# Causal attention scores on TensorE: one 128-row product per head split into two accumulating 64-row products

## The edit

Each head's six products no longer fill one 128-row stack column. The first three and the last three lie in two columns, both in the same 64-row half of the partitions (lower for even heads, upper for odd ones), the three rows for the maxima behind the last three products. A head's score is two matmuls of 48 and 51 rows that accumulate in its bank. The second half of a head is issued, and then the first half of the next head, in the other half of the array. The first half is now what waits for the bank, so this wait comes one head earlier in the order, and the first half of a step's first head is issued before PV of the step ahead of it. The zeroing of rows between the products goes, two of four copies into the second stack too, and the first pass of layer 1's first group uses 48 rows instead of 125.

```diff
@@ attend, TensorE
+                def half_score(q, half):
+
+                    s, j = q // GH, q % GH
+                    n, g, c, kt = plan.steps[s]
+                    sq, sk = stacks[g % 2]
+                    off, rows, own = plan.offset(s), ROWS[half][j % 2], half * GH // 2 + j // 2
+                    if half == 0 and q >= SCORE_BANKS:
+                        pe.wait_ge(S["exped"], q - SCORE_BANKS + 1)
+                    if half and kt == 0 and j == 0:
+                        pe.wait_ge(S[f"rows{n}"], 16 * PARTS)
+                        if g:
+                            pe.wait_ge(S["between"], 16 * 2)
+                    ins = pe.matmul(ps[:, SCORE + q % SCORE_BANKS, off:CH],
+                                    sk[rows, kt // TPC, own, (kt % TPC) * P:(kt % TPC + 1) * P],
+                                    sq[rows, c, own, off:CH], start=(half == 0), stop=(half == 1), skip_group_check=True)
+                    if half:
+                        ins.then_inc(S["scores_kq"], 1)
...
-                    if kt == 0:
-                        pe.wait_ge(S[f"rows{n}"], 16 * PARTS)
-                        if g:
-                            pe.wait_ge(S["between"], 16 * 4)
                     for j in range(GH):
                         if j in (1, 3):
                             for m in slots[at[j // 2]:at[j // 2 + 1]]:
                                 first_pass(m)
-                        q = GH * s + j
-                        if q >= SCORE_BANKS:
-                            pe.wait_ge(S["exped"], q - SCORE_BANKS + 1)
-                        pe.matmul(ps[:, SCORE + q % SCORE_BANKS, off:CH],
-                                  sk[:, kt // TPC, j, (kt % TPC) * P:(kt % TPC + 1) * P],
-                                  sq[:, c, j, off:CH], start=True, stop=True, skip_group_check=True)\
-                            .then_inc(S["scores_kq"], 1)
+                        half_score(GH * s + j, 1)
+                        if GH * s + j + 1 < GH * len(plan.steps):
+                            half_score(GH * s + j + 1, 0)
                     if s >= PV_LAG:
                         pv(s - PV_LAG)
                     for m in slots[at[2]:]:
@@ attend, rows for the maxima
-                                sp.dma_start(stacks[g % 2][0][MAX_ROW + i:MAX_ROW + i + 1, c, :, :],
+                                sp.dma_start(stacks[g % 2][0][MAX_ROW + i::HALF, c, GH // 2:GH, :],
@@ project, VectorE
-                for r0, r1 in BETWEEN:
-                    dve.memset(stacks[0][r1 - 32:r1, first:, :, :], 0.0).then_inc(S["cleared"], 1)
```

More of the change, by code:

```diff
@@ L66 @@
 HALF = P // 2
[L67 to L70, removed]
+MAX_ROW = FIRST_PRODUCTS * D
+ROWS = [[slice(odd * HALF, odd * HALF + MAX_ROW + extra) for odd in range(2)] for extra in (0, PARTS)]
 LAT = 64
@@ L138, in __init__ @@
         self.per_group, self.first_chunk = len(chunks), chunks[0][0]
-        self.whole_items = len(chunks) if tile0 else 0
         self.items = [(g, c, first) for g in range(NG) for c, first in (chunks if g % 2 == 0 else reversed(chunks))]
@@ L383, in project @@
     S = Stage(nc, k["pool"], "x_in0 x_in1 x_in2 x_in3 consts wlin tan chain valid_in zeroed masks "
-              "w_in tables ones mm ev_act ev_dve raw v high rest mid low stacked cleared")
+              "w_in tables ones mm ev_act ev_dve raw v high rest mid low stacked")
     rot = layer == 1
@@ L454, in _ @@
                     sp.wait_ge(S[part], NCH)
-                sp.wait_ge(S["cleared"], 2)
                 sp.wait_ge(S["ones"], 3)
@@ L626, in _ @@
                                  .to_broadcast([P, NT, H, 1])).then_inc(S["ones"], 1)
-                for i, (r0, r1) in enumerate(BETWEEN):
-                    pool.wait_ge(S["ones"], i + 1)
+                for odd in range(2):
+                    r1 = (odd + 1) * HALF
+                    pool.wait_ge(S["ones"], odd + 1)
                     pool.memset(stacks[1][r1 - 32:r1, :, :, :].bitcast(F32), TWO_ONES).then_inc(S["ones"], 1)
@@ L675, in attend @@
         wide_mask, unread = sb("wide_mask", [P, CH], BF16), sb("masked_scores", [P, 2, CH])
-        chunk_max = sb("chunk_max", [P, 2, GH, TPC, NCH])
+        chunk_max = sb("chunk_max", [P, 2, 2, GH // 2, TPC, NCH])
         neg_max = sb("neg_max", [P, 2, GH * TPC])
@@ L685, in _ @@
                 sp.dma_start(wo[:, :, :], wo_in.rearrange("(t p) n -> p t n", p=P)).then_inc(S["w_in"], 16)
[L686 to L690, removed]
+                for odd in range(2):
+                    own = slice(odd * HALF + MAX_ROW, odd * HALF + MAX_ROW + PARTS)
+                    sp.dma_start(stacks[1][1][own, :, :, :], stacks[0][1][own, :, :, :]).then_inc(S["between"], 16)
                 def rows_after(s):
@@ L755, in first_pass @@
                         at = (j // 2) * width if masked else 0
-                        rows = slice(0, MAX_ROW) if n < plan.whole_items else FIRST_ROWS[j % 2]
-                        ins = pe.matmul(banks[j % 2][:, at:at + width], sq[rows, c, j, i * P:(i + 1) * P],
-                                        sk[rows, cc, j, 0:width], start=True, stop=not masked, skip_group_check=True)
+                        rows, own = ROWS[0][j % 2], j // 2
+                        ins = pe.matmul(banks[j % 2][:, at:at + width], sq[rows, c, own, i * P:(i + 1) * P],
+                                        sk[rows, cc, own, 0:width], start=True, stop=not masked, skip_group_check=True)
                         if masked and j % 2:
@@ L780, in pv @@
                     ins.then_inc(S["pv_done"], 1)
+                def half_score(q, half):
[14 more added lines that the diff above has]
+                        ins.then_inc(S["scores_kq"], 1)
                 for m in plan.steps_slots(-1):
                     first_pass(m)
-                for s, (n, g, c, kt) in enumerate(plan.steps):
-                    sq, sk = stacks[g % 2]
-                    off = plan.offset(s)
+                half_score(0, 0)
+                for s in range(len(plan.steps)):
                     slots = plan.steps_slots(s)
                     at = [(len(slots) * i + 2) // 3 for i in range(4)]
-                    if kt == 0:
-                        pe.wait_ge(S[f"rows{n}"], 16 * PARTS)
-                        if g:
-                            pe.wait_ge(S["between"], 16 * 4)
                     for j in range(GH):
@@ L841, in _ @@
                 for i in range(2):
-                    dve.memset(chunk_max[:, i, :, :, :], 0.0).then_inc(S["mask_in"], 1)
+                    dve.memset(chunk_max[:, i, :, :, :, :], 0.0).then_inc(S["mask_in"], 1)
                 dve.wait_ge(S["mask_in"], 4)
@@ L861, in read_bank @@
                     if j0 == "all":
-                        dve.tensor_reduce(chunk_max[:, n % 2, :, i, cc].rearrange("p (h o) -> p o h", o=2),
+                        dve.tensor_reduce(chunk_max[:, n % 2, :, :, i, cc],
                                           banks[:, :, 0:2 * width].rearrange("p o (h n) -> p o h n", h=2), AX.X,
@@ L872, in read_bank @@
                                 scale=1.0, scalar=-3e38, op0=ALU.add, op1=ALU.max,
-                                accum_out=chunk_max[:, n % 2, j0 + odd, i, cc:cc + 1])
+                                accum_out=chunk_max[:, n % 2, odd, j0 // 2, i, cc:cc + 1])
                         ins.then_inc(S["bank_read"], 1)
                     else:
-                        dve.tensor_reduce(chunk_max[:, n % 2, j0:j0 + 2, i, cc], banks, AX.X, ALU.max)\
+                        dve.tensor_reduce(chunk_max[:, n % 2, :, j0 // 2, i, cc], banks, AX.X, ALU.max)\
                             .then_inc(S["bank_read"], 1)
@@ L879, in read_bank @@
                         dve.wait_ge(S["bank_read"], m + 1)
-                        dve.tensor_reduce(neg_max[:, n % 2, :], chunk_max[:, n % 2, :, :, 0:c + 1]
-                                          .rearrange("p h i c -> p (h i) c"), AX.X, ALU.max,
+                        dve.tensor_reduce(neg_max[:, n % 2, :], chunk_max[:, n % 2, :, :, :, 0:c + 1]
+                                          .rearrange("p o h i c -> p (o h i) c"), AX.X, ALU.max,
                                           negate=True).then_inc(S["max_out"], 1)
@@ L928, in load_stack @@
         s, keys = d // 2, d % 2
-        row, part, r0 = SLOT_ROWS[j % 2][s], (Q_PART, K_PART)[keys][s], 64 * keys
+        row, own = j % 2 * HALF + s % FIRST_PRODUCTS * D, s // FIRST_PRODUCTS * GH // 2 + j // 2
+        part, r0 = (Q_PART, K_PART)[keys][s], 64 * keys
         c0 = 0 if keys else first
-        eng.dma_start(stack[keys][row:row + D, c0:, j, :], parts[r0 + j * D:r0 + (j + 1) * D, g, part, c0 * CH:])\
+        eng.dma_start(stack[keys][row:row + D, c0:, own, :], parts[r0 + j * D:r0 + (j + 1) * D, g, part, c0 * CH:])\
             .then_inc(done, 16)
```

## The computation

```python
dot = jnp.einsum('bqhd,bkhd->bhqk', q, k)
dot = jnp.where(causal[None, None], dot, -jnp.inf)
attn = jax.nn.softmax(dot, axis=-1)
out = jnp.einsum('bhqk,bkhd->bqhd', attn, v).reshape(b, t, h * d)
return out @ Wo
```

## Baseline

| what | value |
|---|---|
| device time, median of 3 (us) | 1306.46 (1304.57 to 1365.32) |
| the profiled execution's time / its span (us) | 1309.07 / 1307.8 |
| busy: PE, DVE, ACT (us) | 1124.6, 882.3, 728.5 |
| 200 to 300 us (layer 0 attention): PE, DVE, ACT busy (us), ACT instructions | 94.29, 84.06, 71.61, 147 |
| 300 to 400 us (the same) | 96.34, 85.92, 74.80, 163 |
| 400 to 500 us (the same) | 95.43, 62.59, 78.61, 163 |
| 800 to 900 us (layer 1 attention) | 92.35, 78.70, 68.00, 170 |
| score matmuls L800, busy (us), mean (ns), count | 298.4, 343, 1025 |
| first-pass matmuls L757 | 200.6, 379, 992 |
| exponentials L830 | 496.1, 514, 1088 |
| first-pass maxima L876, mean (ns), count | 1219, 320 |
| a step 256 queries wide, at 302.33 us: its exponentials start at 302.71 and four take (us) | 1.41 |

### Profiler output for the unedited kernel

One profiled execution on the slowest core, in us unless ns is written; L12 is line 12 of the kernel. 1 busy time (PEld: TensorE's weight loads), 2 busy tenths in 40 slices (PEclk: granted clock), 3 DMA queues, 4 the chain that ended last, 5 costly groups with the idle time before them and its releaser, 6 DMA issues. The chain is left out here.

```text
span 1307.8 us, 19461 instructions; the slowest of 8 cores (1295.6 to 1307.8 us)
## 1 busy us (share of the span) xinstructions
PE 1124.6 (86%) x6471; PEld 478.6 (37%) x6534; DVE 882.3 (67%) x1751; ACT 728.5 (56%) x1633; POOL 243.5 (19%) x253
## 2 busy tenths in 40 slices
PE   7878899999999998786977897989973798879987
PEld 3512222223222223674342221322222355655556
DVE  5689988888887652896579884888312576237733
ACT  4416677777777776514532676667861356225631
POOL 4300000002000011023840000100011442223311
PEclk9959999999999999877987999989996799999999
DMA  4434003201300000301131203030004100320000
GB/s 112 90 48 85 4 1 59 41 2 27 72 1 2 1 2 1 103 1 65 38 67 30 45 8 67 2 67 8 1 2 127 51 2 13 101 69 1 7 16 21
DMA packets 55742, 47.57 MB, mean 36 GB/s; under 512 B 20364, under 2 KB 51680, under 8 KB 55264
## 3 DMA queue, kind: packets, MB, share of 16 engines
q1 hardware_dynamic: 55642, 46.32, 15.7%
HBM read 20.24 MB, written 0.66 MB: 16 GB/s over the span
## 5 line engine op out<-in xcount | busy, mean ns | idle before, releaser
L830 ACT ACTIVATE probs<-banks 128x512 f32<-128x512 f32 (+3 forms) x1088 | 496.1, 514 | 253.4 <-PE banks L800 219.6
L876 DVE TENSOR_REDUCE chunk_max<-banks 128x2 f32<-128x1024 f32 x320 | 376.9, 1219 | 73.9 <-PE banks L757 72.5
L800 PE MATMUL banks<-stack_q,stack_k 128*128 128x512 bf16 (+3 forms) x1025 | 298.4, 343 | 14.3 <-ACT probs L830 11.9
L757 PE MATMUL banks<-stack_k,stack_q 64*128 64x512 bf16 (+5 forms) x992 | 200.6, 379 | 51.8 <-DVE chunk_max L876 20.1
L777 PE MATMUL banks<-probs,values 128*17 128x512 f32 (+3 forms) x2176 | 241.3, 516 | 2.4 <-ACT probs L830 1.8
L721 POOL TENSOR_SCALAR_AFFINE_SELECT probs<-probs 128x512 f32<-128x512 f32 x88 | 56.3, 640 | 719.1 <-ACT probs L830 719.1
L800 PEld LDWEIGHTS banks<-stack_q,stack_k 128*128 128x128 bf16 x1088 | 87.4, 97 | 278.1 <-ACT probs L830 188.3
L870 DVE CUSTOM_DVE_ANT_0 masked_scores<-banks,wide_mask 128x384 f32<-128x384 f32 x192 | 112.0, 621 | 31.1 <-PE banks L757 25.0
L757 PEld LDWEIGHTS banks<-stack_k,stack_q 64*128 64x128 bf16 (+1 forms) x992 | 49.5, 94 | 203.9 <-issue 82.7
L1477 PE MATMUL banks<-wqkv,hT 128*128 128x512 f32 x132 | 70.3, 678 | 2.0 <-issue 1.7
L1608 ACT ACTIVATE probs_l<-probs_l,nmax 128x256 f32<-128x256 f32 x80 | 40.1, 505 | 50.1 <-DVE nmax L1732 50.1
(11 more groups left out here) (191 smaller groups left out, 1289.9 us busy)
## 6 DMA issues: line engine op xcount, KB each, us to landing
stack_k<-parts SPq DMA_DIRECT2D x192, 64.0 KB, 2.3
stack_q<-parts SPq DMA_DIRECT2D x96, 64.0 KB, 2.3
stack_q<-parts SPq DMA_DIRECT2D x96, 32.0 KB, 2.0
wqkv<-in_L_ffn_wqkv SPq DMA_DIRECT2D x6, 512.0 KB, 16.8
w<-in_L_ffn_w SPq DMA_DIRECT2D x8, 320.0 KB, 3.5
x_tok<-in_L_attn_x SPq DMA_DIRECT2D x4, 512.0 KB, 8.1
rope<-in_c_rope SPq DMA_DIRECT2D x1, 2048.0 KB, 8.1
xpos<-in_c_xpos SPq DMA_DIRECT2D x2, 768.0 KB, 5.4
```

Source lines behind the costliest of these rows:

```text
L757: ins = pe.matmul(banks[j % 2][:, at:at + width], sq[rows, c, j, i * P:(i + 1) * P], sk[rows, cc, j, 0:width], start=True, stop=not masked ...
L800: pe.matmul(ps[:, SCORE + q % SCORE_BANKS, off:CH], sk[:, kt // TPC, j, (kt % TPC) * P:(kt % TPC + 1) * P], sq[:, c, j, off:CH], start=Tru ...
L830: act.activation(probs[:, s % PROBS, j, off:CH], ps[:, SCORE + q % SCORE_BANKS, off:CH], ACT.Exp)\
L876: dve.tensor_reduce(chunk_max[:, n % 2, j0:j0 + 2, i, cc], banks, AX.X, ALU.max)\
```

## Timing with the edit

Run time went up by 5.1%.

The change makes the kernel slower: 1372.36 us against 1305.51 us, ratio 1.0506 with a 95% interval of 1.0467 to 1.0544. Both times are medians over all executions, and the ratio leaves disturbed ones out.

A forecast was written before the change was run, and what follows sets the result against it. TensorE was taken to bound both attentions, with the moved wait's loop set against its saving. Layer 0 plus 2 us or so and layer 1 plus 14 summed to plus 16, giving 1322 us, range 1275 to 1350.

The forecast's parts named there:

- TensorE's columns and tilings: Both attentions: successive 64-row pairs cost only their columns; up to four tiling changes of 0.1 us saved per step, some 80 us.
- The chain of a full step: Attention steps: loop of score, two exponentials, semaphore, half score, PV to next score takes 2.92 us; before 2.8 or less.
- The strongest way to the other side: Both attentions: shorter loop or early exponentials leave VectorE's 2.5 us as limit; half the 80 us comes through, 1266 us.
- The sum over the steps: Both attentions: layer 0 plus 2 us or so, layer 1 plus 14, small saving on zeroing; sum plus 16 us.
- Narrow steps: 256-wide steps about 1.9 us, as much as or a little more than now; layer 0's narrow ones partly repay full-step losses.
- Full steps: Layer 0's about 112 lose 0.1 to 0.4 us each; layer 1's 52 lose 0.1 to 0.3 each.

## Afterwards

### Why the prediction was wrong

**What the time went into.** The main cause is the wait for a score bank, which the change puts one head earlier, ahead of PV. Each step now runs round a closed loop: a score, two exponentials, the first half of the next step's first score, PV, the next score. With that wait alone moved in the kernel before, nothing split, the kernel took 1384.3 us against 1306.0. With three quarters of every exponential left out the changed kernel fell from 1372.4 to 1312.4 us, the kernel before only from 1306.0 to 1304.7. Moving the wait back is no cure: with all matmuls split but the two halves of a head issued together behind the wait at its old place, the kernel took 1379.2 us, as the second half of the same head then lengthens the loop (2.87 us for a full step, against 2.93 with the change and 2.44 to 2.79 before). In the trace 49 of the 65 us lie in steps in which both kernels had the full clock.

**TensorE's columns and tilings: right.** The prediction said that two 64-row pairs in succession cost only their columns and that a change of row tiling costs 0.1 us. After, pairs of scores and first pass start 0.22 us apart where they stood 0.32 apart before. The Trainium skill (TensorEngine Tiling (Array Packing), Key Properties) says that changing the tiling mode drains TensorE; the 0.10 us for each change of rows in this trace agrees with that. With the exponentials cut this saving shows: steps with two first-pass slots took 2.55 us in the split kernel and 2.79 in the other.

**The chain of a full step: right.** The prediction expected the loop to take 2.92 us; the trace has 2.92 between two steps at 239.99 and 242.91, and a median of 2.93 over 53 steps. The strongest way to the other side, that the exponentials would run ahead, did not occur: ScalarE was idle 0.82 us before a full step's four, in the median.

**The sum over the steps: this step failed.** The prediction gave layer 0 "plus 2 us or so", as losses of full steps "are partly paid by narrow ones", and layer 1 plus 14. Measured on one core: plus 33.8 and plus 29.2. Three terms were mis-sized:
- Narrow steps paid nothing back. The prediction took a 256-wide step to need 1.9 us with the change, "as much as or a little more than now". In layer 1 the 1.9 came true (1.88 with one slot), but the same steps had needed only 1.59. By mean length, 384-wide steps of layer 0 went from 2.42 to 2.51 us, 256-wide ones from 2.19 to 2.43, 128-wide ones from 1.95 to 2.23: about 9 us lost over 47 steps, where a gain was expected.
- Full steps lost 0.21 us each in layer 0, by the means 2.98 and 3.19 of 112 steps, 24 us. The prediction put 0.1 to 0.4 on each; that alone is 11 to 45 us, so a sum of 2 was not what its own terms gave. The 12 steps of one slot lost most, 2.44 to 2.93. In layer 1 it put 0.1 to 0.3 on each of 100 steps and summed them at 0.14; the 52 full ones lost 0.28 each and the 48 of 256 queries 0.20, together 24 us.
- The clock was not in the sum. Steps at a lower clock in either kernel were 12.9 us slower on balance, 8.9 of it in layer 1, mostly at the start of its attention, where the clock was 0.50 for 15 us more. These 12.9 us are contained in the losses above.

The forecast of 1322 us with a range up to 1350 therefore had the mechanism and about a quarter of its size: 16 us of 66.

**Why the wait is so dear.** Before, a step also was a closed chain, only with one exponential in it: a score, 0.48, one exponential 0.54, 0.06, the fourth score to PV 0.32, PV to the next score 0.99, that is 2.39, and full steps with no or one first-pass slot took 2.44. With the exponentials cut to a quarter, steps of layer 1 with no slot fell from 2.44 to 2.12, so this chain did hold them; those with one slot fell only to 2.38 and those with two stayed at 2.79, what TensorE's own order needs. One more exponential on the chain raised the floor to 2.93, above all of these. With three score banks there is nothing to spend: PV has one of the eight banks and the first pass four. The Trainium skill (PSUM — Partial Sum Buffer, Specifications (TRN2) and The four PSUM rules) states eight banks in a partition and that one matmul's output lies in one bank; here a 512-wide float32 score fills one, and no run tried a fourth.

### What to carry to other kernels

Where a buffer is short, follow the wait for it round a whole period (producer, consumer, the instruction that waits, what stands behind it in order) and add up the loop before and after; an instruction moved ahead takes its wait with it, and all that follows in the queue pays. Sum that floor over every kind of step, narrow ones too, and never book a gain for a step without its old length beside it. Busy time of TensorE says little here: matmuls that a wait pulls apart no longer overlap and count for longer. With the wait alone moved it rose by 44 us, with the same matmuls.

### What the runs showed of the hardware that was not expected

A lighter load on TensorE ahead of a dense stage went with a later rise of its clock. In the 15 us before the first exponential of layer 1 TensorE was busy 11.5 us on core 0 in the three programs whose first pass there has 125 rows, and the clock rose to 2.4 GHz no later than 1.1 us after that exponential. In the four programs with 48 or 64 rows it was busy 7.2 to 7.6 us, and the clock rose 11.5 to 42.4 us after it. One of these four changed nothing else, though it ran on a chip with lower clocks, where the clock rose to 0.81 only. The Trainium skill (TensorE: Matmul & The Clock Gate, Part 1) says that the throttled state is the default and activity releases it. The rises agree with that. What followed fits it less well. With the halves of a head issued together the clock stood at 0.50 for the first 30 us of layer 1's steps with TensorE busy 14.10 and 14.66 of 15 us, and in the changed kernel it averaged 0.79 and 0.55 with 12.66 and 14.26. The three programs with split scores had a lower clock over the span (0.891 to 0.934) than the kernel before (0.923 to 0.943), although TensorE was busy for as much of it or more. Why was not found.
